# A gated cross-attention and quantized FFN block: the last row tile's FFN worked in two column halves, small VectorE blocks split, and every engine's order laid out anew

## The chip, the cores and the metric

One Trainium2 chip, one NeuronCore of it. The metric is the time on the device in microseconds (us) of one launch of the whole program. A profile gives beside it the span from the first to the last instruction.

## The reference, cut to what matters

```python
# x (4, 256, 256), ctx (4, 512, 256), mask (4, 512), w1 (1024, 256), w2 (256, 1024), f32
def xattn(q, ctx, mask):                 # q = layernorm(x)
    scores = einsum('bsd,bmd->bsm', q, ctx) / sqrt(256)
    attn = softmax(where(mask, scores, -1e30))
    return einsum('bsm,bmd->bsd', attn, ctx)      # zero if no token is valid
def bitlinear(x, w):                     # x to 8 bits by its row's maximum, w to -1, 0, 1 by its mean
    return einsum('bsd,hd->bsh', activation_quant(x), weight_quant(w))
x = x + tanh(g_xattn[0]) * xattn(layernorm(x), ctx, mask)
h = gelu(bitlinear(layernorm(x), w1))
x = x + tanh(g_ffn[0]) * bitlinear(h, w2)
```

## The kernel before, in words

The 1024 rows of x are 8 row tiles of 128 rows, two to a batch. Everything lies in SBUF; the 8 banks of PSUM are given out by tables (`SCORE_BANK`, `FFN_BANK` and so on). Each engine has one list of calls, written out by hand, and runs them strictly in that order; semaphores tell it when an operand is there. A call that waits therefore holds up all that stands behind it on its engine.

For a batch b, VectorE takes the layer norm's statistics (`ln1_stats`) and GpSimd (POOL in the profile) centres the rows (`centre1`) and raises the variance to -0.5 (`ln1_rstd`, L316 and L318). TensorE (PE) transposes the rows and the context. ScalarE (ACT) copies each transposed block out of PSUM rounded (`split_xsT_hi`, `split_cT_hi`), and VectorE (DVE) writes what the rounding left (`split_xsT_lo`, `split_cT_lo`). The scores of row tile t are three pairs of matmuls, `scores_a`, `_b` and `_c`. VectorE's `mask_and_max(t)` (L626) adds the mask and finds the row maximum, ScalarE's `exp(t)` follows, and `transpose_E`, `split_ET_hi`, `split_ET_lo` and `readout_a`, `_b`, `_c` give the readout. VectorE's `add_readout` (L672) makes x1 and `ln2_stats` (L679, L682) its statistics.

From there on each row tile is on its way through the FFN. GpSimd centres (`centre2`, L332) and makes rstd (`ln2_rstd`, L338 and L340); VectorE's `row_absmax`, `quant1_scales` give the scale; GpSimd quantizes (`quant1`, L344) and makes a descale (`hidden_descale`, L352). PE transposes the 8-bit rows, ScalarE copies them out (`copy_q1T`), `hidden(t)` is 4 matmuls of 512 columns, `gelu(t)` (L525) writes a row tile of 128x1024 into one of four buffers of h. VectorE finds the row maximum (`hidden_absmax`, L725) and its reciprocal (`quant2_scales`, L730); GpSimd quantizes 128x1024 (`quant2`, L371) for row tiles 0 to 6, and VectorE does it for row tile 7 (`quant2_last`, L736); PE transposes 4 blocks (L966), ScalarE copies 128x1024 out (`copy_q2T`, L532), `ffn_out` is 8 matmuls (L974), VectorE's `add_ffn` (L742) adds x1, and SyncE (SP) stores.

The weights have a chain of their own: ScalarE's `weight_abs(0)` and `(1)` (L497) sum |w1| and |w2| by row, PE's `sum_weight_abs` over rows, VectorE's `weight_mean(i)` (L704 to L713) gives `w_mean`, `w_inv` and a constant, ScalarE quantizes w1 (`quant_w1`) and GpSimd w2 (`quant_w2`, L364, which waits for `w_inv` of w2), SP moves both with transposing DMAs (`move_w1` L269, `move_w2` L274), and VectorE (`copy_w1T`, L718) and ScalarE (`copy_w2T`, L509) widen them. `hidden(0)` waits for both halves of w1T.

GpSimd's other large item is `split_c_lo(b)` (L327), a subtraction over 128x1024. At the start PE runs `WARM` matmuls on zeros (`warm_up`, L846) and some `keep_warm` (L849).

Of the kernel before, what the change touches and what calls it, by code (L numbers as in the profile page):

```python
# [48 lines left out]
def gated_block(nc, x, ctx_in, mask, g_xattn, g_ffn, w1, w2, out):  # L49
# [11 lines left out]
    WARM = 10  # L61

    with ExitStack() as stack:
# [242 lines left out]
        def _(pool):  # L306
# [86 lines left out]
            quant1(0)
            hidden_descale(0)
            ln2_rstd(1)
            quant1(1)
# [751 lines left out]
```

## Time and profile before

| | us |
|---|---|
| median of 3 runs | 65.64 |
| the three runs | 64.07, 65.64, 66.01 |
| the profiled execution, its own time | 64.31 |
| the span in the profile | 62.5 |
| time around the span | 1.8 |

In the span PE is busy 56.1 us, DVE 51.6, ACT 50.4 and POOL 43.1. A busy count leaves out the small pauses between an engine's instructions, so an engine with many small instructions is fuller than its count says. A timeline gives the start and the length of each instruction; as instructions of one engine overlap by some hundredths, the time that one costs is read from its start to the next one's start.

### The profile page before, as it was taken

The page shows a single profiled execution, that of the slowest core. Times are in us where ns is not written, and L with a number is a line of the kernel's source. Part 1 is how long each engine was busy: PE and PEld are TensorE (multiplying, and loading weights), DVE is VectorE, ACT ScalarE, POOL GpSimd, SP SyncE. Part 2 cuts the span into 40 slices and gives each one's busy share as a digit, 9 for nine tenths or more (in the row PEclk, how much of TensorE's full clock was granted, in tenths as well). Part 3 has the DMA queues.
Part 4 walks back from the last instruction along what each step waited for, and adds up shares of the span by engine and source line. Part 5 has one row for each costly group of instructions (what it writes and reads, how often), then busy time and mean ns, then how long its engine had stood idle before and what let it go on. Part 6 is the DMA issues. An engine that isn't in the chain of part 4 may idle for free.

```text
span 62.5 us, 1266 instructions
## 1 busy us (share of the span) xinstructions
PE 56.1 (90%) x382; PEld 43.0 (69%) x382; DVE 51.6 (83%) x152; ACT 50.4 (81%) x79; POOL 43.1 (69%) x74
## 2 busy tenths in 40 slices
PE   2999999999999999999999999999995299989920
PEld 0336866898989988897889856894641158769810
DVE  3129696649999999999999999999989999999530
ACT  0442999979999999999997997935988999999200
POOL 4000787892039749889888999898989998898000
PEclk9999999999999999999999999999999999999999
DMA  0799999999800008405800000000000002003742
GB/s 0 244 329 412 232 415 371 373 398 402 342 5 10 0 5 158 94 0 112 145 0 0 10 0 0 0 0 0 5 0 0 0 0 84 0 10 93 248 168 84
DMA packets 7115, 7.42 MB, mean 119 GB/s; under 512 B 3524, under 2 KB 5572, under 8 KB 7108
## 3 DMA queue, kind: packets, MB, share of 16 engines
q1 hardware_dynamic: 6816, 6.82, 33.7%
q10 hardware_dynamic: 292, 0.52, 2.5%
q8 instruction: 3, 0.05, 0.4%
q14 instruction: 4, 0.03, 0.2%
HBM read 5.51 MB, written 1.05 MB: 105 GB/s over the span
## 4 chain that ended last, share of the span: by engine, by line
DVE 51%; PE 26%; issue 9%; POOL 9%; DVEq 0%; POOLq 0%
DVE absmax L725 10%; PE psum L846 7%; DVE E L626 6%; DVE cT_lo L648 6%; DVE ET_lo L653 6%; PE psum L974 6%; POOL q L371 4%; DVE x L672 3%; DVE stats L679 3%; DVE absmax L686 3%; PE psum L859 2%; PE psum L849 2%; DVE qscale L696 2%; PE psum L889 2%; DVE readout_scale L666 2%
## 5 line engine op out<-in xcount | busy, mean ns | idle before, releaser
L725 DVE TENSOR_REDUCE absmax<-h 128x1 f32<-128x1025 f32 x8 | 9.7, 1214 | 0.0
L327 POOL TENSOR_TENSOR c_lo<-c_sb,c_hi 128x1024 fp32r<-128x1024 f32 x4 | 9.6, 2388 | 0.0
L532 ACT ACTIVATE q2T<-psum 128x1024 bf16<-128x1024 int8 x8 | 7.8, 1039 | 1.8 <-PE psum L966 1.7
L322 POOL TENSOR_SCALAR xs<-x_sb,mv 128x256 f32<-128x256 f32 x6 | 2.8, 480 | 9.2 <-DVE mv L612 9.2
L525 ACT ACTIVATE h<-psum,descale 128x1024 f32<-128x1024 f32 x8 | 8.8, 1120 | 0.4 <-POOL q L371 0.2
L371 POOL TENSOR_SCALAR q<-h,qscale 128x1024 int8<-128x1024 f32 x7 | 7.8, 1114 | 0.4
L974 PE MATMUL psum<-w2T,q2T 128*128 128x256 bf16 x64 | 8.0, 273 | 0.0
L955 PE MATMUL psum<-w1T,q1T 128*128 128x512 bf16 x32 | 7.7, 380 | 0.1
L626 DVE CUSTOM_DVE_ANT_0 E<-psum,mask_bias,rstd 128x512 f32<-128x512 f32 x8 | 6.0, 744 | 1.8 <-PE psum L903 1.3
L974 PEld LDWEIGHTS psum<-w2T,q2T 128*128 128x128 bf16 x64 | 6.0, 98 | 0.8
L485 ACT ACTIVATE E<-E,neg_max 128x512 f32<-128x512 f32 x8 | 5.9, 738 | 0.4 <-DVE neg_max L626 0.4
L889 PE MATMUL psum<-cT_hi,xsT_hi 128*128 128x512 f32 x16 | 5.7, 438 | 0.1
L931 PE MATMUL psum<-c_hi,ET_lo 128*128 128x256 f32 x32 | 5.3, 287 | 0.2 <-DVE ET_lo L653 0.2
L653 DVE TENSOR_TENSOR ET_lo<-psum,ET_hi 128x512 fp32r<-128x512 f32 x8 | 5.4, 681 | 0.0
L846 PE MATMUL psum<-warm 128*128 128x512 bf16 x10 | 4.2, 610 | 1.2 <-DVE warm L745 1.2
L896 PE MATMUL psum<-cT_hi,xsT_lo 128*128 128x512 f32 x16 | 5.3, 412 | 0.0
L903 PE MATMUL psum<-cT_lo,xsT_hi 128*128 128x512 f32 x16 | 5.3, 410 | 0.0
L919 PE MATMUL psum<-c_hi,ET_hi 128*128 128x256 f32 x32 | 5.2, 285 | 0.0
L492 ACT ACTIVATE ET_hi<-psum 128x512 fp32r<-128x512 f32 x8 | 4.9, 615 | 0.3 <-PE psum L910 0.3
L609 DVE BATCH_NORM_STATS2 stats<-x_sb 128x6 f32<-128x256 f32 x8 | 3.0, 415 | 2.5 <-DMA x_sb<-in_x_dram 2.5
L925 PE MATMUL psum<-c_lo,ET_hi 128*128 128x256 f32 x32 | 5.0, 278 | 0.0
L955 PEld LDWEIGHTS psum<-w1T,q1T 128*128 128x128 bf16 x32 | 2.8, 98 | 3.1 <-DVE x L672 0.3
(85 smaller groups left out, 144.3 us busy)
## 6 DMA issues: line engine op xcount, KB each, us to landing
w_sb<-in_L_ffn_w_dram SPq DMA_DIRECT2D x2, 1024.0 KB, 10.8
c_sb<-in_ctx_dram SPq DMA_DIRECT2D x3, 512.0 KB, 7.3
x_sb<-in_x_dram SPq DMA_DIRECT2D x4, 256.0 KB, 5.3
out_dram<-x1c SPq DMA_DIRECT2D x8, 128.0 KB, 1.8
c_sb<-in_ctx_dram ACTq DMA_DIRECT2D x2, 256.0 KB, 4.1
mask_sb<-in_mask_BxS_bk_dram SPq DMA_DIRECT2D x1, 256.0 KB, 6.2
w1m<-w1q SPq DMA_TRANSPOSE x2, 3.5
w2m<-w2q SPq DMA_TRANSPOSE x2, 2.7
```

What stands on the lines that cost most here:

```text
L327: pool.tensor_tensor(c_lo[:, b % 2, :, :], c_sb[:, b, :, :], c_hi[:, b % 2, :, :].bitcast(F32), ALU.subtract).then_inc(c_lo_ok, 1)
L371: pool.tensor_scalar(q2[:, t % HBUF, :], h[:, t % HBUF, 0:H], qscale2[:, t:t + 1], QMAX, ALU.mult, ALU.mult).then_inc(q2_ok, 1)
L485: act.activation(E[:, t % EBUF, :], E[:, t % EBUF, :], ACT.Exp, bias=neg_max[:, t:t + 1], scale=-1.0, accum_out=row_sum[:, t:t + 1]).then_ ...
L525: act.activation(h[:, t % HBUF, 0:H], psum[:, n:n + 2, :].rearrange("p a n -> p (a n)"), ACT.Gelu, scale=descale1[:, t:t + 1]).then_inc(ge ...
L532: act.activation(q2T[:, t % HBUF, :].rearrange("p (g i r) -> p g i r", i=2, r=P), pairs(psum[:, Q2_BANK[t], 0:H // 4]), ACT.Copy).then_inc ...
L626: dve.tensor_tensor_reduce(out=E[:, t % EBUF, :], in0=psum[:, SCORE_BANK[t], :], in1=mask_bias[:, t // RT, :], scale=rstd1[:, t:t + 1], sc ...
L653: dve.tensor_tensor(ET_lo[:, t % EBUF, :], psum[:, PROB_BANK[t], :], ET_hi[:, t % EBUF, :].bitcast(F32), ALU.subtract).then_inc(ET_lo_ok, 1)
L725: dve.tensor_reduce(absmax2[:, t:t + 1], h[:, t % HBUF, :], AX.X, ALU.max, apply_absolute_value=True).then_inc(absmax2_ok, 1)
L846: pe.matmul(psum[:, WARM_BANK, :], warm[:, 0:P], warm[:, :], start=True, stop=True)
L889: pe.matmul(psum[:, SCORE_BANK[t], :], xsT_hi[:, b % 2, k, rows], cT_hi[:, b % 2, k, :], start=(k == 0), stop=False)
L955: last = pe.matmul(psum[:, HIDDEN_BANKS[t] + n, :], q1T[:, k, t, :], w1T[:, k, n * BANK:(n + 1) * BANK], start=(k == 0), stop=(k == KD - 1))
L974: last = pe.matmul(psum[:, FFN_BANK[t], 0:D], q2T[:, t % HBUF, j * P:(j + 1) * P], w2T[:, j, :], start=(j == 0), stop=(j == HT - 1))
```

## The change

- The FFN of row tile 7 is cut into two halves of 512 columns, up to the last transposes: `hidden_last(n)`, `gelu_last(n)`, `absmax_last(n)` (the maximum of the first half is left in a spare column of h, that of the second half takes it in), `quant2_last(n)`, `transpose_q2_last(n)`. The copy out of PSUM is shared: ScalarE takes the first half (`copy_q2T_last`), VectorE the second (`copy_q2T_dve`). `ffn_last(n)` is 4 matmuls a half.
- `readout_scales` is cut into `batch_gate`, `invert_sums` and `readout_scales`, and `quant1_scales` into `invert_absmax1`, `quant1_scales` and `invert_qscale1`, so that other work stands between a small operation and the one that reads its result.
- Waits that an earlier wait covers are dropped on DVE, PE and POOL.
- `WARM` goes from 10 to 8; the six `keep_warm` matmuls stay. ScalarE loads the Gelu table by a call of its own (`load_gelu`) behind `copy_q1T(0)`.
- The order on every engine and the tables of PSUM banks are new.

```diff
-    WARM = 10
+    WARM = 8
-        HIDDEN_BANKS = (6, 2, 0, 6, 3, 0, 3, 5)
+        HIDDEN_BANKS = (6, 4, 6, 4, 6, 4, 4)
+        LAST_BANK = (0, 7)
-        FFN_BANK = (2, 0, 7, 2, 1, 0, 6, 0)
+        FFN_BANK = (3, 2, 1, 6, 4, 0, 4, 1)
...
+            move_w2(0)
             move_w1(0)
-            move_w2(0)
+            move_w2(1)
             move_w1(1)
-            move_w2(1)
...
                 pool.wait_ge(absmax2_ok, t + 1)
-                pool.wait_ge(k2_ok, 1)
+                if t == 0:
+                    pool.wait_ge(k2_ok, 1)
...
+            def gelu_last(n):
+                t = NT - 1
+                act.wait_ge(hidden_mm, t + 1 + n)
+                if n == 0:
+                    act.wait_ge(descale1_ok, t + 1)
+                    act.wait_ge(q2_ok, t - HBUF + 1)
+                act.activation(h[:, t % HBUF, n * BANK:(n + 1) * BANK], psum[:, LAST_BANK[n], :], ACT.Gelu,
+                               scale=descale1[:, t:t + 1]).then_inc(gelu_ok, 1)
...
+            def absmax_last(n):
+                t = NT - 1
+                dve.wait_ge(gelu_ok, t + 1 + n)
+                if n == 0:
+                    dve.tensor_reduce(h[:, t % HBUF, H + 1:H + 2], h[:, t % HBUF, 0:BANK], AX.X, ALU.max,
+                                      apply_absolute_value=True).then_inc(half_max_ok, 1)
...
-            def quant2_last():
+            def quant2_last(n):
                 t = NT - 1
-                dve.wait_ge(qscale2_ok, t + 1)
-                dve.wait_ge(q2_tr, t - HBUF + 1)
-                dve.tensor_scalar(q2[:, t % HBUF, :], h[:, t % HBUF, 0:H], qscale2[:, t:t + 1], QMAX, ALU.mult, ALU.mult)\
-                    .then_inc(q2_last_ok, 1)
+                cols = slice(n * BANK, (n + 1) * BANK)
...
+            def copy_q2T_dve():
+                t = NT - 1
+                dve.wait_ge(q2_tr, t + 2)
+                dve.wait_ge(ffn_mm, t - HBUF + 1)
+                dve.tensor_copy(q2T[:, t % HBUF, BANK:H].rearrange("p (g i r) -> p g i r", i=2, r=P),
+                                pairs(psum[:, LAST_Q2_BANK[1], 0:BANK // 4])).then_inc(q2T_dve_ok, 1)
...
+            def ffn_last(n):
+                t = NT - 1
+                pe.wait_ge((q2T_ok, q2T_dve_ok)[n], (t + 1, 1)[n])
+                for j in range(HT // 2 * n, HT // 2 * (n + 1)):
+                    last = pe.matmul(psum[:, FFN_BANK[t], 0:D], q2T[:, t % HBUF, j * P:(j + 1) * P], w2T[:, j, :],
+                                     start=(j == 0), stop=(j == HT - 1))
```

What stands on POOL from the last `centre1` (`xs`) to the third `split_c_lo` (`c_lo`), before (`w2q` is `quant_w2`, `x1c` is `centre2`, `q` is `quant1`):

```order
L322 TENSOR_SCALAR xs<-x_sb,mv 128x256 x2
L327 TENSOR_TENSOR c_lo<-c_sb,c_hi 128x1024
L364 TENSOR_SCALAR w2q<-w_sb,w_inv 128x1024
L332 TENSOR_SCALAR x1c<-x,mv 128x256
L364 TENSOR_SCALAR w2q<-w_sb,w_inv 128x1024
L332 TENSOR_SCALAR x1c<-x,mv 128x256
L316 TENSOR_SCALAR var<-mv 128x2
L318 TENSOR_TENSOR rstd<-var,power 128x2
L338 TENSOR_SCALAR var<-mv 128x2
L340 TENSOR_TENSOR rstd<-var,power 128x2
L327 TENSOR_TENSOR c_lo<-c_sb,c_hi 128x1024
```

The same place on POOL in the changed kernel:

```order
L331 TENSOR_TENSOR c_lo<-c_sb,c_hi 128x1024
L326 TENSOR_SCALAR xs<-x_sb,mv 128x256 x2
L336 TENSOR_SCALAR x1c<-x,mv 128x256 x2
L370 TENSOR_SCALAR w2q<-w_sb,w_inv 128x1024
L342 TENSOR_SCALAR var<-mv 128x2
L344 TENSOR_TENSOR rstd<-var,power 128x2
L370 TENSOR_SCALAR w2q<-w_sb,w_inv 128x1024
L320 TENSOR_SCALAR var<-mv 128x2
L322 TENSOR_TENSOR rstd<-var,power 128x2
L348 TENSOR_SCALAR q<-x1c,qscale 128x2x128 x2
L331 TENSOR_TENSOR c_lo<-c_sb,c_hi 128x1024
```

Both `centre2` of batch 0 now stand ahead of `quant_w2(0)`, and both `quant1` of batch 0 ahead of the third `split_c_lo`.

On DVE, the rows around `copy_w1T(0)` (`w1T`) before (`cT_lo` is the last `split_cT_lo`, `absmax` is `row_absmax(0)`, `x` is `add_readout`):

```order
L633 TENSOR_TENSOR xsT_lo<-psum,xsT_hi 128x512
L648 TENSOR_TENSOR cT_lo<-psum,cT_hi 128x512
L718 TENSOR_SCALAR w1T<-w1m 128x4x2x128
L626 ISA E,neg_max<-psum,mask_bias,rstd 128x512
L626 ISA neg_max 128x1
L648 TENSOR_TENSOR cT_lo<-psum,cT_hi 128x512
L686 TENSOR_REDUCE absmax<-x1c 128x2
```

And around `copy_w1T(0)` in the changed kernel:

```order
L696 TENSOR_SCALAR readout_scale<-inv_sum,gate 128x1 x2
L673 TENSOR_TENSOR cT_lo<-psum,cT_hi 128x512
L703 SCALAR_TENSOR_TENSOR x<-psum,readout_scale,x_sb 128x256 x2
L754 TENSOR_SCALAR w1T<-w1m 128x4x2x128
L710 BN_STATS stats<-x 128x6 x2
L713 BN_AGGR mv<-stats 128x2 x2
L690 RECIPROCAL inv_sum<-row_sum 128x2
L678 TENSOR_TENSOR ET_lo<-psum,ET_hi 128x512
```

The copy now stands behind `row_absmax(0)`, the last `split_cT_lo` and both `add_readout` of batch 1, directly ahead of `ln2_stats(1)`.

The end of PE's list, from `transpose_q2(6)` on, before:

```order
L966 MATMUL psum<-ident,q 128x128 x4
L974 MATMUL psum<-w2T,q2T 128x256 x8
L966 MATMUL psum<-ident,q 128x128 x4
L974 MATMUL psum<-w2T,q2T 128x256 x24
L63 UNCONDITIONAL_BRANCH
```

And in the changed kernel (L1037 and L1046 are the last row tile's transposes and matmuls):

```order
L1072 MATMUL psum<-ident,q 128x128 x4
L1081 MATMUL psum<-w2T,q2T 128x256 x8
L1037 MATMUL psum<-ident,q 128x128 x2
L1081 MATMUL psum<-w2T,q2T 128x256 x8
L1037 MATMUL psum<-ident,q 128x128 x2
L1081 MATMUL psum<-w2T,q2T 128x256 x8
L1046 MATMUL psum<-w2T,q2T 128x256 x8
L63 UNCONDITIONAL_BRANCH
```

The four transposes of row tile 7 are now two pairs with `ffn_out(5)` between them; the matmuls behind `transpose_q2(6)` are 32 in both.

## Rows read from the trace of the kernel before

**Rows 1.** The stretch 22.75 to 55.68 us: length; busy us (instructions) of PE, PEld, DVE, ACT, POOL.
```profile
22.75:55.68 32.93, 30.41 (x217) 23.07 (x215) 31.76 (x92) 30.04 (x45) 30.39 (x48) 1.00 0.14 29
```
**Rows 2.** POOL's timeline, 18 to 34 us: start, length, line, operation, idle before and releaser.
```profile
22.75 1.12 POOL L364 TENSOR_SCALAR w2q<-w_sb,w_inv 128x1024 int8<-128x1024 f32 x1 [1.31 <-DVE w_inv L708]
23.85 0.48 POOL L332 TENSOR_SCALAR x1c<-x,mv 128x256 f32<-128x256 f32 x1
...
25.40 0.48 POOL L332 TENSOR_SCALAR x1c<-x,mv 128x256 f32<-128x256 f32 x1
25.97 0.19 POOL L316 TENSOR_SCALAR var<-mv 128x2 f32<-128x2 f32 x1
...
27.31 0.89 POOL L340 TENSOR_TENSOR rstd<-var,power 128x2 f32<-128x2 f32 x1
28.17 2.39 POOL L327 TENSOR_TENSOR c_lo<-c_sb,c_hi 128x1024 fp32r<-128x1024 f32 x1
30.81 0.48 POOL L344 TENSOR_SCALAR q<-x1c,qscale 128x256 int8<-128x256 f32 x1 [0.25 <-DVE qscale L696]
...
33.67 0.72 POOL L332 TENSOR_SCALAR x1c<-x,mv 128x256 f32<-128x256 f32 x1
```
**Rows 3.** POOL's timeline, 54 to 58 us.
```profile
54.56 1.12 POOL L371 TENSOR_SCALAR q<-h,qscale 128x1024 int8<-128x1024 f32 x1
55.77 1.75 POOL L358 TENSOR_SCALAR descale<-absmax,k 128x1 f32<-128x1 f32 x5
```
**Rows 4.** The timeline of the tail, PE and ACT, 53 to 62.5 us.
```profile
53.35 4.94 ACT L532 ACTIVATE q2T<-psum 128x1024 bf16<-128x1024 int8 x5
55.74 0.40 PE L966 MATMUL psum<-ident,q 128*128 128x128 f16 x4 [0.22 <-POOL q L371]
...
57.07 2.78 PE L974 MATMUL psum<-w2T,q2T 128*128 128x256 bf16 x24
```
**Rows 5.** DVE's timeline: the row maximum of tile 1, `w_inv` of w2, the last addition.
```profile
13.30 0.75 DVE L626 CUSTOM_DVE_ANT_0 E<-psum,mask_bias,rstd 128x512 f32<-128x512 f32 x1 [1.30 <-PE psum L903]
...
22.48 0.17 DVE L708 RECIPROCAL w_inv<-w_mean 128x1 f32<-128x1 f32 x1
...
59.89 0.48 DVE L742 SCALAR_TENSOR_TENSOR x1c<-psum,descale,x 128x256 f32<-128x256 f32 x1 [0.39 <-PE psum L974]
```
**Rows 6.** Groups of instructions: count | busy us, mean ns of one | idle before.
```profile
L648 DVE TENSOR_TENSOR cT_lo<-psum,cT_hi 128x512 fp32r<-128x512 f32 x6 | 4.0, 678 | 0.0
...
L846 PE MATMUL psum<-warm 128*128 128x512 bf16 x10 | 4.2, 610 | 1.2 <-DVE warm L745 1.2
...
L679 DVE BATCH_NORM_STATS2 stats<-x 128x6 f32<-128x256 f32 x8 | 3.0, 412 | 0.0
```
**Rows 7.** PE's timeline, two pairs of a score tile's six matmuls.
```profile
14.33 0.70 PE L889 MATMUL psum<-cT_hi,xsT_hi 128*128 128x512 f32 x2
14.87 0.62 PE L896 MATMUL psum<-cT_hi,xsT_lo 128*128 128x512 f32 x2
```
**Rows 8.** DVE's timeline around `quant1_scales(1)`, 36 to 37 us.
```profile
36.31 0.15 DVE L692 RECIPROCAL inv_absmax<-absmax 128x2 f32<-128x2 f32 x1
36.56 0.33 DVE L696 TENSOR_SCALAR qscale<-rstd,inv_absmax 128x1 f32<-128x1 f32 x2
```
**Rows 9.** DVE's copies of w1T and its quantization of row tile 7, and POOL at that moment.
```profile
27.24 0.42 DVE L718 TENSOR_SCALAR w1T<-w1m 128x1024 bf16<-128x1024 int16 x1
33.69 0.44 DVE L718 TENSOR_SCALAR w1T<-w1m 128x1024 bf16<-128x1024 int16 x1
55.80 0.75 DVE L736 TENSOR_SCALAR q<-h,qscale 128x1024 int8<-128x1024 f32 x1
...
55.77 0.82 POOL L358 TENSOR_SCALAR descale<-absmax,k 128x1 f32<-128x1 f32 x1
```
**Rows 10.** SP's timeline, the first transposing DMAs, and how long those of w1 take to land.
```profile
22.54 1.32 SPq L269 DMA_TRANSPOSE w1m<-w1q  x1
...
w1m<-w1q SPq DMA_TRANSPOSE x2, 3.5
```

More of the change, by code:

```diff
@@ L380, in _ @@
             centre1(5)
+            split_c_lo(0)
             ln1_rstd(2)
-            split_c_lo(0)
+            split_c_lo(1)
             centre1(6)
             centre1(7)
-            split_c_lo(1)
+            centre2(0)
+            centre2(1)
             quant_w2(0)
-            centre2(0)
+            ln2_rstd(0)
             quant_w2(1)
-            centre2(1)
             ln1_rstd(3)
-            ln2_rstd(0)
+            quant1(0)
+            quant1(1)
             split_c_lo(2)
[L393 to L396, printed above, removed]
             centre2(2)
             centre2(3)
+            ln2_rstd(1)
             split_c_lo(3)
             quant1(2)
+            hidden_descale(0)
             quant1(3)
@@ L403, in _ @@
             centre2(4)
+            centre2(5)
             ln2_rstd(2)
-            centre2(5)
             quant2(0)
+            quant1(4)
             descale_ffn(0)
-            quant1(4)
             quant1(5)
             hidden_descale(2)
+            quant2(1)
             centre2(6)
@@ L413, in _ @@
             ln2_rstd(3)
-            quant2(1)
+            descale_ffn(1)
             quant1(6)
@@ L586, in _ @@
             gelu(1)
+            copy_w2T(1)
+            gelu(2)
             copy_q2T(0)
-            gelu(2)
             copy_q1T(2)
             gelu(3)
+            copy_q2T(1)
             gelu(4)
@@ L593, in _ @@
             copy_q1T(3)
-            copy_q2T(1)
             copy_q2T(2)
             gelu(6)
-            gelu(7)
+            gelu_last(0)
             copy_q2T(3)
+            gelu_last(1)
             copy_q2T(4)
@@ L825, in _ @@
             hidden_absmax(5)
+            add_ffn(1)
             quant2_scales(5)
@@ L941, in transpose_q1, with hidden_last, transpose_q2_last @@
                 last.then_inc(q1_tr, 1)
+            def hidden_last(n):
+                t = NT - 1
+                for k in range(KD):
+                    last = pe.matmul(psum[:, LAST_BANK[n], :], q1T[:, k, t, :], w1T[:, k, n * BANK:(n + 1) * BANK],
+                                     start=(k == 0), stop=(k == KD - 1))
+                last.then_inc(hidden_mm, 1)
+            def transpose_q2_last(n):
+                t = NT - 1
+                pe.wait_ge(q2_last_ok, n + 1)
+                dst = psum[:, LAST_Q2_BANK[n], :].bitcast(F16)
+                for g in range(BANK // (2 * P)):
+                    last = pe.transpose(dst[:, g * P:(g + 1) * P],
+                                        q2[:, t % HBUF, n * BANK + 2 * P * g:n * BANK + 2 * P * (g + 1)].bitcast(F16),
+                                        ident16[:, :])
+                last.then_inc(q2_tr, 1)
+            def ffn_last(n):
+                t = NT - 1
+                pe.wait_ge((q2T_ok, q2T_dve_ok)[n], (t + 1, 1)[n])
+                for j in range(HT // 2 * n, HT // 2 * (n + 1)):
+                    last = pe.matmul(psum[:, FFN_BANK[t], 0:D], q2T[:, t % HBUF, j * P:(j + 1) * P], w2T[:, j, :],
+                                     start=(j == 0), stop=(j == HT - 1))
+                if n == 1:
+                    last.then_inc(ffn_mm, 1)
             def sum_weight_abs(i):
-                pe.wait_ge(ones_ok, 1)
                 pe.wait_ge(w_abs_ok, i + 1)
```

377 lines of the change are left out of this document (214 added, 163 removed).

## The prediction

> **What bounds the kernel now.** I read the stretches first, then the timelines of POOL, PE and DVE, and last the groups of instructions. By its busy count POOL is the least loaded engine of the four. But from 22.75 us, where it gets `w_inv` of w2, to 55.68 us, where it ends `quant2(6)`, it is busy for 30.39 of 32.93 us [rows 1]. Most of the rest is pauses of about 0.1 us between short instructions, which a busy count leaves out: from the start of the second `centre2` at 25.40 to the next instruction at 25.97 is 0.57 us for one of 0.48 [rows 2]. The largest wait for another engine in this stretch is 0.25 us, at 30.81 for a scale of VectorE, of which some 0.15 is more than the usual pause [rows 2]. DVE is busy 31.76 us in the same stretch [rows 1]; it is as full, but its rows wait for nothing the profile can name, and its work reaches POOL in time. So I take POOL as the engine that sets 55.68.
>
> From there PE sets the end. It gets row tile 6 from POOL (54.56 plus 1.12 is 55.68) and starts its transposes at 55.74 [rows 3, 4]. Behind them stand 8 matmuls, the transposes of row tile 7, and 24 matmuls from 57.07 on, ending at about 59.85; DVE's last addition starts at 59.89, and the span ends with its store at 62.5 [rows 4, 5]. From 55.74 to 59.89 is 4.15 us of PE without a hole. ScalarE's last five copies run from 53.35 to 58.29 [rows 4], ahead of the last eight matmuls, so they are not the bound.
>
> At the other end, POOL has idled 1.31 us when it starts at 22.75, and it starts because DVE's `w_inv` comes at 22.65 (22.48 plus 0.17) [rows 2, 5]. The time thus splits: until w_inv is there, s = 22.75; POOL's chain, 32.93; PE's tail, 4.21 to the last addition; and 2.6 to the end of the span. 22.75 + 32.93 + 4.21 + 2.61 = 62.5; with 1.8 around it, 64.31.
>
> **Term 1, when the chain starts.** In the new order VectorE does more before `weight_mean(1)`. Before, 9.35 us pass from `mask_and_max(1)` at 13.30 to w_inv at 22.65 [rows 5]. Into this piece come `split_xsT_lo(3)`, 0.60 (as a `cT_lo` of the same size: 678 ns less an overlap of 0.08), `ln2_stats(0)`, 0.82 for two statistics and some 0.05 to 0.1 for the two small ones behind them (412 ns each [rows 6]), and two small instructions, 0.2: +1.65. Out of it go one `cT_lo`, 0.60, and the copy and product of the gates, 0.3: -0.9. The stall between a reciprocal and the product that reads it goes once. That stall is 36.56 - 36.31 = 0.25 less the 0.08 that a reciprocal costs with something else behind it: 0.17 [rows 8]. New is a wait. `mask_and_max(2)` now stands right behind `mask_and_max(1)` and one `cT_lo`, 0.68 + 0.60 = 1.28 of work, while PE needs for tile 2 two sets of four transposes and three pairs of matmuls. The pairs cost 0.54 each (14.33 to 14.87) [rows 7], 1.6 together, and eight transposes some 0.7: 2.3. So DVE idles 1.0. What is behind it there is everything for batch 0's readout. Together 9.35 + 1.65 - 0.9 - 0.17 + 1.0 = 10.9.
>
> It starts earlier: DVE waited 1.30 for PE at 13.30 [rows 5], and of PE's list the two matmuls of the gates (0.3) are now done before the first scores. Two warm-up matmuls fewer are at most 2 x 0.42 = 0.84 (4.2 us for ten [rows 6]), but the transposes behind them need the context's first half, which was there when the ten were through and may have been there little earlier; they and what follows may also run at the lower clock. The ten starts are 0.42 us apart, which is 512 columns at 1.2 GHz, the lower of the two levels. I take 0.3 for it, bounds -0.2 (a loss, if the transposes run at half speed) and +0.84. So `mask_and_max(1)` at 12.7 (11.9 to 13.2), w_inv at 12.7 + 10.9 = 23.6, and POOL at 23.7. Bounds 22.75 (the front gains its full 0.84) and 24.4. Term 1: +0.95, from 0.0 to +1.65.
>
> **Term 2, the length of POOL's chain.** Both `centre2` of batch 0 move ahead of `quant_w2(0)`, into a wait: -0.48 - 0.57 = -1.05 [rows 2]. The same instructions otherwise stand there up to `quant2(6)`: two weights, six more centrings, five rstd, two c_lo, eight quant1, four pairs of descales, three descales of the FFN and seven quant2. The real wait at 30.81 goes, -0.15, since both `quant1` of batch 0 now come two rstd later. Two centrings of batch 2 that stood apart are now a pair, -0.1. Waits dropped on POOL are worth between 0 and 0.1 each for five calls; I take 0.1 in all. Term 2: -1.4, from -1.9 to -1.0. It assumes that nothing new makes POOL wait. I looked at the nearest: `quant1(6)` needs `row_absmax(3)`, which needs `centre2(7)` and then `ln2_rstd(3)`, now behind `quant2(1)`; `descale_ffn(1)` (0.26 and a pause) stands there to cover it, and two scales of DVE are as long. `quant2(5)` and `(6)`: by a count along DVE's list their scales come some 0.6 us ahead of POOL.
>
> **Term 3, the tail.** Behind `transpose_q2(6)` PE has the same four transposes and 32 matmuls as before, in another cutting, so 4.15 remains. The halves make the last row tile ready earlier, but PE reaches it no earlier. ScalarE saves half a copy (4.94 / 5 / 2 = 0.5 [rows 4]) and pays the fixed part of one more gelu; DVE pays one more reduction, quantization and a copy of 512 columns, together about 1.0, in a stretch where it waited for PE before each of its last three additions (0.39 before the last [rows 5]). None of this is on the path; if the cover is gone, the price is that of DVE's copy, up to 0.6. New waits (for `add_ffn(2)` to `(4)`) hold PE's `ffn_out(6)` and all behind it, if DVE is late; by the same count DVE is there 0.2 to 0.5 us ahead. Term 3: 0, from -0.1 to +0.6.
>
> **Term 4, all other edits: 0.** The split scales save DVE some 0.17 + 0.25 for each batch, and an extra instruction between a reduction and its reciprocal 0.1 for some tiles, about 1.5 in all after 23 us, but POOL's chain hides it. The Gelu table's load moves into ScalarE's slack: `gelu(0)` now waits for `hidden_descale(0)`, which stands behind the fourth c_lo.
>
> The sum is +0.95 - 1.4 + 0 = -0.45. Against the profiled execution: 64.31 - 0.45 = 63.9. That execution lies low among the four times known (64.07, 64.31, 65.64, 66.01). I set the forecast against their middle, 64.98, since a median of new runs falls anywhere among such times: 64.98 - 0.45, about 64.5.
>
> **Where DVE and POOL meet.** Three rows show POOL lengthened while DVE runs a fast copy. `rstd` takes 0.89 at 27.31 while w1T is written from 27.24; a `centre2` takes 0.72 instead of 0.48 at 33.67, with w1T from 33.69; and a `descale` of 0.26 takes 0.82 at 55.77, with the quantization of row tile 7 from 55.80 [rows 2, 9]. In all three POOL paid, and DVE's copies kept 0.42 and 0.44. None shows a DVE copy that comes when POOL is well inside a long instruction. The change makes just this. SP now issues `move_w2(0)` first, and that waits for `quant_w2(0)`, s + 1.12. `move_w1(0)` is issued 1.3 later and lands 3.5 after that [rows 10]: s + 5.9. POOL starts the third c_lo at s + 5.4 (two weights 2.2, two rstd 2.2, two quant1 1.0) and runs it 2.39 [rows 2], to s + 7.8. So `copy_w1T(0)` cannot come before c_lo has begun, and DVE gets to it near its landing, while before it ran at 27.24, ahead of c_lo at 28.17. Bounds of its cost: 0 to DVE, or the remainder of c_lo, 1.9. I take 0, the nearest rows being three in which DVE did not wait.
>
> The Trainium skill, on its page "SBUF — State Buffer" (section "Who interferes with whom"), says that VectorE in its two-port modes and GpSimd share one pair of ports, which the one that begins first keeps for its whole instruction while the other stands still. The three rows agree that one blocks the other, at 0.19 to 0.56 us; by the rule DVE's copy would now wait for the end of c_lo, and that is rival A.
>
> **Rival A, slower: w1T is caught behind c_lo.** If POOL's c_lo holds DVE, `copy_w1T(0)` ends at s + 7.8 + 0.35 instead of s + 6.3. `ln2_stats(1)` stands directly behind it; its first result comes 0.75 later, at s + 8.9. POOL, done with c_lo at s + 7.8, needs it at once for `centre2(2)` and idles 1.1 us on the path. The second copy meets the fourth c_lo, and its delay of up to 0.4 may add to it through `hidden(0)`. The time is -0.45 + 1.1 + 0 to 0.5, so +0.65 to +1.15 against before, 65.9. For it: the landing time is tied to POOL's own chain, so that the meeting is nearly sure. Against it: no row shows DVE waiting. It decides as soon as the copy's length exceeds about 1.2 us, the slack that mv of batch 1 has.
>
> **Rival B, faster: the front gives what it can.** If the context is there early, DVE's wait at `mask_and_max(2)` is short, and POOL's chain starts at 22.8 instead of 23.7, the sum is -1.4 less some of the pauses, -1.6: 63.4. For it: DVE waited 1.30 for PE early on [rows 5]. Against it: scores c of tile 2 cannot be done before two score tiles are through PE.
>
> **Rival C, slower: an engine of the middle or the tail is late.** The single place is `quant2(6)`: if `gelu(6)`, whose `hidden(6)` now waits for `gelu(5)` (one pair of banks), comes over 0.6 us later than I count, POOL and then PE wait for it; price 0.5 to 1.5 us, 65.9.
>
> **How the numbers follow.** Chances: forecast 0.45, A 0.25, B 0.20, C 0.10. About 2%, 1.3 us, is what a measurement of this kernel can tell from no change. Of the forecast's 0.45 I count 0.09 as faster by over 2% (its own range is -1.6 to +0.4), 0.34 within and 0.02 slower; of A 0.15 within and 0.10 slower; of B 0.17 faster and 0.03 within; of C 0.03 within and 0.07 slower. That gives 0.26, 0.55 and 0.19. The range runs from B with a low median (62.8) to A with a high one (66.4).
>
> **What would show it right or wrong.** Right: POOL with under 0.5 us of waits between its first w2q and `quant2(6)`, w2q starting at 23.3 to 24.2, 4.1 to 4.3 us from the last full q2 transposes to the last addition. Wrong by A: a w1T of DVE that takes over 1 us and a wait of `x1c` on `mv` of 1 us behind the third c_lo. Wrong by B: w2q starts before 23.0. Term 3 is wrong if the last addition comes under 3.9 us after `transpose_q2(6)`, or if PE waits for q2T or for an `add_ffn`. The whole is wrong if POOL idles over 1 us in its chain for something I called covered, or if the tail begins with another engine than POOL.

## The result, and the profile of the changed kernel

The changed kernel is slower: 65.91 us median of 4 runs (65.58 to 66.28) against 65.0 for the kernel before (64.07 to 66.01). The ratio is 1.0247, 95% interval 1.0204 to 1.0289. The forecast was a small gain, -0.45 us, and a median of about 64.5. That the measured time lies inside the range says little; the sign was wrong. The executions of the kernel before fall in two groups, 64.0 to 64.7 and 65.6 to 66.2, and the ratios compare undisturbed ones, so the time to hold against 65.91 is the lower group (65.91 / 1.0247 is 64.3), not the middle of four, 64.98, from which the forecast started.

The profiled execution took 65.96 us with a span of 64.2, against 64.31 and 62.5: +1.65. It is read in the same three places as before. First POOL's timeline in the changed kernel, from the start of the chain to its first long wait and the second one, and at its end:

```profile
24.12 1.12 POOL L370 TENSOR_SCALAR w2q<-w_sb,w_inv 128x1024 int8<-128x1024 f32 x1 [0.60 <-DVE w_inv L744]
...
28.67 0.93 POOL L348 TENSOR_SCALAR q<-x1c,qscale 128x256 int8<-128x256 f32 x2
29.57 2.40 POOL L331 TENSOR_TENSOR c_lo<-c_sb,c_hi 128x1024 fp32r<-128x1024 f32 x1
33.11 0.95 POOL L336 TENSOR_SCALAR x1c<-x,mv 128x256 f32<-128x256 f32 x2 [1.14 <-DVE mv L713]
...
35.08 2.39 POOL L331 TENSOR_TENSOR c_lo<-c_sb,c_hi 128x1024 fp32r<-128x1024 f32 x1
...
39.87 0.66 POOL L357 TENSOR_SCALAR descale<-inv_qscale,rstd,k 128x1 f32<-128x1 f32 x2 [0.68 <-DVE inv_qscale L734]
...
55.90 1.12 POOL L377 TENSOR_SCALAR q<-h,qscale 128x1024 int8<-128x1024 f32 x1
```

The chain starts at 24.12 (22.75 before, [rows 2]) and ends at 57.02 (55.68, [rows 3]). It is 32.90 us long, as long as before, though two centrings have left it. The reader sees where they went: a wait of 1.14 behind the third c_lo and one of 0.68 before a pair of descales, neither of which [rows 2] have. The same stretch by busy time (length; PE, PEld, DVE, ACT, POOL), to be held against [rows 1]:

```profile
24.12:57.02 32.90, 29.09 (x209) 21.94 (x208) 31.57 (x86) 29.27 (x43) 29.06 (x46) 1.00 0.15 33
```

POOL's busy time is 1.33 lower than before and the stretch no shorter. DVE's is about as high as before, with six instructions fewer. Its timeline, 29 to 38 us, shows on what:

```profile
29.20 0.87 DVE L703 SCALAR_TENSOR_TENSOR x<-psum,readout_scale,x_sb 128x256 f32<-128x256 f32 x2
29.98 2.27 DVE L754 TENSOR_SCALAR w1T<-w1m 128x1024 bf16<-128x1024 int16 x1
32.17 0.74 DVE L710 BATCH_NORM_STATS2 stats<-x 128x6 f32<-128x256 f32 x2
32.83 0.29 DVE L713 BATCH_NORM_AGGREGATE mv<-stats 128x2 f32<-128x6 f32 x2
...
37.04 0.72 DVE L754 TENSOR_SCALAR w1T<-w1m 128x1024 bf16<-128x1024 int16 x1
```

The copy w1T takes 2.27 us where it took 0.42 [rows 9]. It begins 0.41 after c_lo and ends at 32.25, 0.28 after c_lo's end at 31.97. Nothing stands there as a wait: the profile shows the instruction as begun, and just long. The second copy, at 37.04, takes 0.72 and ends at 37.76, 0.29 after the fourth c_lo's end at 37.47. Behind the first stand the statistics of batch 1, and POOL, free since 31.97 and waiting for them, starts at 33.11, 0.86 after the copy's end.

DVE's front, its row maxima of tiles 1 and 2 and `w_inv` of w2:

```profile
13.05 0.74 DVE L651 CUSTOM_DVE_ANT_0 E<-psum,mask_bias,rstd 128x512 f32<-128x512 f32 x1
...
15.25 0.75 DVE L651 CUSTOM_DVE_ANT_0 E<-psum,mask_bias,rstd 128x512 f32<-128x512 f32 x1 [0.85 <-PE psum L982]
...
23.85 0.17 DVE L744 RECIPROCAL w_inv<-w_mean 128x1 f32<-128x1 f32 x1
```

Held against [rows 5]: the wait of 1.30 at tile 1 is gone, one of 0.85 at tile 2 has come, and w_inv is 1.37 later. Last, PE's tail and DVE's last addition:

```profile
57.16 0.38 PE L1072 MATMUL psum<-ident,q 128*128 128x128 f16 x4 [0.30 <-POOL q L377]
57.38 1.04 PE L1081 MATMUL psum<-w2T,q2T 128*128 128x256 bf16 x8
...
60.23 1.04 PE L1046 MATMUL psum<-w2T,q2T 128*128 128x256 bf16 x8
```
```profile
61.30 0.48 DVE L799 SCALAR_TENSOR_TENSOR x1c<-psum,descale,x 128x256 f32<-128x256 f32 x1 [0.27 <-PE psum L1046]
```

From 57.16 to 61.30 is 4.14 (4.15 before, [rows 4, 5]). So of the 1.65: +1.37 start, -0.03 chain, +0.07 from POOL's last full quantization to the last addition (4.28 against 4.21), and +0.24 that lies behind the last addition, in the store and around the span. This is one execution against one. By the ratios of this run and of a_again below, the loss is 1.4 to 1.6 us, and part of the +1.37 and all of the +0.24 are within what executions of one kernel differ by; both are taken up under term 1 and in the last section.

### The profile page after: what moved, and what is told of

It reads as the page before. It is cut to its first block, busy times and chain, and to the rows that moved or that the text cites. A ratio compares the mean times of both kernels' runs of the same rounds, so it can differ in the third digit from the quotient of the medians.

```text
span 64.2 us, 1225 instructions
## 1 busy us (share of the span) xinstructions
PE 56.1 (87%) x380; PEld 43.2 (67%) x380; DVE 53.6 (83%) x155; ACT 50.5 (79%) x81; POOL 42.6 (66%) x74
## 3 DMA queue, kind: packets, MB, share of 16 engines
HBM read 5.51 MB, written 1.05 MB: 102 GB/s over the span
## 4 chain that ended last, share of the span: by engine, by line
PE 48%; POOL 21%; DVE 17%; issue 9%; DVEq 0%
POOL q L377 9%; PE psum L922 6%; PE psum L974 5%; PE psum L982 4%; PE psum L966 4%; PE psum L942 4%; PE psum L1081 4%; DVE w1T L754 4%; POOL descale L357 3%; POOL q L348 3%; POOL x1c L336 3%; PE psum L935 3%; PE psum L989 3%; PE psum L925 3%; DVE x L703 3%
## 5 line engine op out<-in xcount | busy, mean ns | idle before, releaser
L762 DVE TENSOR_REDUCE absmax<-h 128x1 f32<-128x1025 f32 x7 | 8.4, 1207 | 0.0
L531 ACT ACTIVATE h<-psum,descale 128x1024 f32<-128x1024 f32 x7 | 7.7, 1111 | 0.3 <-PE psum L1064 0.3
L554 ACT ACTIVATE q2T<-psum 128x1024 bf16<-128x1024 int8 x7 | 7.0, 1041 | 0.8 <-PE psum L1072 0.8
L1081 PE MATMUL psum<-w2T,q2T 128*128 128x256 bf16 x56 | 7.1, 272 | 0.0
L1064 PE MATMUL psum<-w1T,q1T 128*128 128x512 bf16 x28 | 6.9, 379 | 0.1
L336 POOL TENSOR_SCALAR x1c<-x,mv 128x256 f32<-128x256 f32 x8 | 3.8, 479 | 4.7 <-DVE mv L713 4.5
L1081 PEld LDWEIGHTS psum<-w2T,q2T 128*128 128x128 bf16 x56 | 5.2, 98 | 0.7
L999 PEld LDWEIGHTS psum<-c_hi,ET_hi 128*128 128x128 f32 x32 | 4.6, 189 | 1.5 <-DVE neg_max L651 1.2
L1006 PEld LDWEIGHTS psum<-c_lo,ET_hi 128*128 128x128 f32 x32 | 4.6, 189 | 0.4
## 6 DMA issues: line engine op xcount, KB each, us to landing
w_sb<-in_L_ffn_w_dram SPq DMA_DIRECT2D x2, 1024.0 KB, 10.9
```

The source lines that it names most:

```text
L531: act.activation(h[:, t % HBUF, 0:H], psum[:, n:n + 2, :].rearrange("p a n -> p (a n)"), ACT.Gelu, scale=descale1[:, t:t + 1]).then_inc(ge ...
L554: act.activation(q2T[:, t % HBUF, :].rearrange("p (g i r) -> p g i r", i=2, r=P), pairs(psum[:, Q2_BANK[t], 0:H // 4]), ACT.Copy).then_inc ...
L762: dve.tensor_reduce(absmax2[:, t:t + 1], h[:, t % HBUF, 0:H + 1], AX.X, ALU.max, apply_absolute_value=True).then_inc(absmax2_ok, 1)
L999: pe.matmul(psum[:, READOUT_BANK[t], 0:D], ET_hi[:, t % EBUF, j * P:(j + 1) * P], c_hi[:, (t // RT) % 2, j, :], start=(j == 0), stop=False)
L1006: pe.matmul(psum[:, READOUT_BANK[t], 0:D], ET_hi[:, t % EBUF, j * P:(j + 1) * P], c_lo[:, (t // RT) % 2, j, :], start=False, stop=False)
L1064: last = pe.matmul(psum[:, HIDDEN_BANKS[t] + n, :], q1T[:, k, t, :], w1T[:, k, n * BANK:(n + 1) * BANK], start=(k == 0), stop=(k == KD - 1))
```

## The experiments

The theory after this reading was rival A: the copy w1T is caught behind POOL's c_lo, and all that moved on the chain comes from there. The rivals were that the chain is long for another reason (VectorE too full in any order, or ScalarE), that the copy is long because its data come late from the DMA, that the front or the warm-up loses the time, and that the tail's halves do.

**b_w1t_late: the kernel before, with its first copy moved to where it meets c_lo.**

```diff
             split_cT_lo(3, 0)
-            copy_w1T(0)
             mask_and_max(5)
...
             row_absmax(0)
+            copy_w1T(0)
             add_readout(2)
```

> The kernel before with copy_w1T(0) alone moved on VectorE, from ahead of mask_and_max(5) to behind row_absmax(0), so that it comes when GpSimd's third c_lo (28.17 to 30.56 there) is under way. Theory L (a w1T copy that comes inside a c_lo waits for its end): the copy, due at about 29.1, lasts until about 30.6 + 0.3, so 1.7 to 1.9 us instead of 0.42; VectorE is late by 1.4 and GpSimd pays nothing of the 0.19 that it paid; the whole is 0.5 to 1.3 us slower than before. Rival M (the long copy in the changed kernel has another cause, such as late data from its DMA counted into the instruction): the copy lasts 0.42 to 0.5, GpSimd's c_lo at most 0.2 more, and the time is that of before.

Measured: 65.54 us median of 4, ratio 1.0174 (1.0122 to 1.0226). Nothing else of the change is in this kernel. POOL's timeline:

```profile
27.68 2.41 POOL L327 TENSOR_TENSOR c_lo<-c_sb,c_hi 128x1024 fp32r<-128x1024 f32 x1
31.67 0.48 POOL L344 TENSOR_SCALAR q<-x1c,qscale 128x256 int8<-128x256 f32 x1 [1.58 <-DVE qscale L696]
```

and DVE's:

```profile
28.21 0.68 DVE L686 TENSOR_REDUCE absmax<-x1c 128x2 f32<-128x512 f32 x1
28.80 1.58 DVE L718 TENSOR_SCALAR w1T<-w1m 128x1024 bf16<-128x1024 int16 x1
```

The copy takes 1.58 and ends at 30.38, 0.29 after c_lo. Late data are not the cause: the transposing DMA of this half is issued at 22.19 and takes 3.3 to 3.6 to land, so the data lie there three microseconds before the copy starts. POOL's wait for a scale, 0.25 before [rows 2], is 1.58. The chain, 22.46 to 56.58 in its trace, is 34.12 long against 32.93. So one copy of 0.42, placed inside a c_lo, makes the old kernel 1.1 us slower by the ratio.

**a_w1t_scalar: the changed kernel, with both copies on ScalarE.**

```diff
+            def copy_w1T(c):
+                act.wait_ge(w1_moved[c], 16)
+                act.activation(w1T[:, :, 4 * P * c:4 * P * (c + 1)].rearrange("p k (j n) -> p j k n", j=4),
+                               w1m[:, c, :, :].rearrange("p (j k) n -> p j k n", k=KD), ACT.Sign)\
+                    .then_inc(w1T_ok, 1)
...
             copy_w2T(0)
+            copy_w1T(0)
             split_ET_hi(5)
+            copy_w1T(1)
             exp(6)
...
             add_readout(3)
-            copy_w1T(0)
             ln2_stats(1)
...
             quant1_scales(1)
-            copy_w1T(1)
```

> The changed kernel with both w1T copies on ScalarE (Sign, as w2T), ahead of split_ET_hi(5) and of exp(6). Theory L: VectorE's 2.27 and 0.72 go, POOL's wait of 1.14 at centre2(2) falls under 0.3 and its 0.68 at the descale under 0.4; the time falls by 1.2 to 2.0 us, to 63.9 to 64.7, ratio to before 0.985 to 1.00. Rival M (the new order's later start of POOL's chain, 24.12 against 22.75, costs it all, and the waits behind are what POOL would lose anyway): 65.5 to 66.

Measured: 64.53 median of 10 (64.18 to 64.86), ratio 1.0031 (0.9997 to 1.0066). POOL's timeline:

```profile
28.91 2.41 POOL L331 TENSOR_TENSOR c_lo<-c_sb,c_hi 128x1024 fp32r<-128x1024 f32 x1
31.44 0.95 POOL L336 TENSOR_SCALAR x1c<-x,mv 128x256 f32<-128x256 f32 x2
...
38.35 0.66 POOL L357 TENSOR_SCALAR descale<-inv_qscale,rstd,k 128x1 f32<-128x1 f32 x2 [0.55 <-DVE inv_qscale L742]
```

The wait of 1.14 is gone and the time with it. There is a wait at the descales still, 0.55, and one of 0.42 before a quantization at 36.23. Here they have another source: ScalarE carries two copies of 1.04 us each, and DVE waits 1.60 for an `exp` behind them.

**a_w1t_placed and a_placed_again: the changed kernel, with the copies on VectorE where POOL runs short instructions.** SP moves w1 ahead of w2, so that the first half is there in time.

```diff
-            move_w2(0)
             move_w1(0)
-            move_w2(1)
+            move_w2(0)
             move_w1(1)
+            move_w2(1)
...
             readout_scales(1)
+            copy_w1T(0)
             split_cT_lo(3, 1)
...
             add_readout(3)
-            copy_w1T(0)
             ln2_stats(1)
...
             readout_scales(2)
+            copy_w1T(1)
             mask_and_max(6)
...
             quant1_scales(1)
-            copy_w1T(1)
```

> The changed kernel with move_w1 ahead of move_w2 on SP and the w1T copies on VectorE where POOL runs no c_lo: the first ahead of split_cT_lo(3, 1), at about 28.6, where POOL begins quant1(0), the second ahead of mask_and_max(6). Theory L: copies of 0.42 to 0.6, POOL's own instruction at that moment up to 0.3 longer, time 64.1 to 64.8. Rival M: 65.5 to 66.

> a_w1t_placed once more, which had no interval. Theory: 63.8 to 64.5, ratio 0.993 to 1.003, so 2% under the changed kernel of the same call. Rival (other parts of the new order cost as much as the copies): ratio over 1.01.

Measured: 64.81 median of 4 (63.75 to 65.32), too wide for a ratio; so the same kernel was run again, beside the changed kernel unaltered: 64.13 median of 12, ratio 0.9973 (0.994 to 1.0006). DVE's timeline in the first of the two:

```profile
27.98 0.42 DVE L754 TENSOR_SCALAR w1T<-w1m 128x1024 bf16<-128x1024 int16 x1
...
31.45 0.42 DVE L754 TENSOR_SCALAR w1T<-w1m 128x1024 bf16<-128x1024 int16 x1
```

and POOL's:

```profile
23.58 1.12 POOL L370 TENSOR_SCALAR w2q<-w_sb,w_inv 128x1024 int8<-128x1024 f32 x1 [0.42 <-DVE w_inv L744]
...
28.14 1.05 POOL L348 TENSOR_SCALAR q<-x1c,qscale 128x256 int8<-128x256 f32 x2
29.16 2.40 POOL L331 TENSOR_TENSOR c_lo<-c_sb,c_hi 128x1024 fp32r<-128x1024 f32 x1
31.67 1.01 POOL L336 TENSOR_SCALAR x1c<-x,mv 128x256 f32<-128x256 f32 x2
...
53.77 1.12 POOL L377 TENSOR_SCALAR q<-h,qscale 128x1024 int8<-128x1024 f32 x1
```

The copies cost 0.42 each, and POOL pays 0.12 in the pair of quantizations (1.05 for 0.93) and 0.06 in the pair of centrings (1.01 for 0.95). POOL waits for nothing in the chain, which runs from 23.58 to 54.89: 31.31 us. The prediction said 31.5. And 31.31 + 1.14 + 0.68 - 0.12 - 0.06 = 32.95, the 32.90 of the changed kernel: to within about 0.1 us (part of each wait is the usual pause) the two waits are all that separates the chains. The time of this execution, 64.70, is no shorter for it, since 5.53 us pass from its last addition at 59.17 to its end, against 4.42 before; SyncE waited 2.3 for the output's DMA, against 1.4, and why is not known. In the second of the two runs it is 4.78, and the time 64.20.

**a_again: the changed kernel, unaltered, on the chip of that second run.**

> The changed kernel unaltered, beside the others on one chip: 65.5 to 66.2, ratio 1.02 to 1.03.

Measured: 65.65 median of 6, ratio 1.0216 (1.0183 to 1.025). Beside a_placed_again, 64.13, the copies' place is worth 1.5 us, and undoing it takes back the whole loss. In the traced execution the first copy takes 2.31 and POOL waits 1.14 and 0.67: the meeting does not hang on one trace.

**a_warm10: the changed kernel with ten warm-up matmuls.**

```diff
-    WARM = 8
+    WARM = 10
```

> The changed kernel with ten warm-up matmuls again. In its trace the first context's transposes ran from 4.67 with 1.08 for four, at the lower clock, and cT_hi started 0.09 earlier than before. Theory: the two matmuls gave nothing, so ten cost -0.2 to +0.2 us, 65.7 to 66.1. Rival: the earlier start is worth what it saves in full, so ten are 0.4 to 0.8 slower.

Measured: 66.15 median of 4 (65.03 to 67.31), ratio 1.0162 (1.0007 to 1.0317). The interval holds the changed kernel's 1.0247 and nearly reaches 1. Its first four transposes took 1.06, as slow as the 1.08 of the changed kernel, and row maximum 1 came at 13.57. Inconclusive; taken up again below.

**b_no_clo3: does POOL set the pace at all?** The kernel before without the last `split_c_lo`; the readout of batch 3 takes the low parts of batch 1's context in its place.

```diff
             centre2(3)
-            split_c_lo(3)
             quant1(2)
...
-                pe.wait_ge(c_lo_ok, t // RT + 1)
+                pe.wait_ge(c_lo_ok, min(t // RT + 1, 3))
```

> The kernel before without split_c_lo(3), GpSimd's 2.38 us item at 34.83 (the readout of batch 3 then takes the low parts of batch 1's context; only that is left out). If GpSimd alone sets the pace from 22.75 to 55.68, the end comes up to 2.4 us earlier. If VectorE is equally full there, as its 31.76 busy of 32.93 say, GpSimd finds its scales not ready (qscale1(2) comes at 36.9, it would be there at 34.9) and the gain is only 0.3 to 0.9 us: 63.4 to 64.0 for runs at the lower end.

Measured: 64.10, 64.17, 66.01 and 66.17, ratio 0.9971 (0.9902 to 1.004). POOL's timeline, where c_lo is missing and at the chain's end:

```profile
37.51 0.94 POOL L344 TENSOR_SCALAR q<-x1c,qscale 128x256 int8<-128x256 f32 x2 [2.02 <-DVE qscale L695]
...
39.60 0.48 POOL L332 TENSOR_SCALAR x1c<-x,mv 128x256 f32<-128x256 f32 x1 [0.52 <-DVE mv L681]
...
55.20 1.12 POOL L371 TENSOR_SCALAR q<-h,qscale 128x1024 int8<-128x1024 f32 x1
```

2.4 us of work are taken from POOL, and it waits 2.54 us for VectorE in these two places. The chain, 23.38 to 56.32, is 32.94 long: unchanged. The traced execution is that of 66.01, so its time says nothing: its chain starts 0.63 later than before, and PE's granted clock was 0.67 from 50 to 53 us and 0.79 from there to 56.32. The chain can be read even so, for POOL does not wait in that stretch: from the pair of quantizations at 43.48 to the end are 12.84 us, and 12.83 before (42.85 to 55.68). POOL's list is full, but VectorE's is just as long, and shortening POOL's alone is worth nothing that the ratio can tell.

**b_tail: the kernel before, with the last row tile in halves and the shared copy, and nothing else of the change.** It takes all new functions of the diff (`hidden_last` to `ffn_last`); the lists of DVE and PE at the end become:

```diff
+LAST_BANK = (5, 6)
+LAST_Q2_BANK = (5, 4)
...
             add_ffn(3)
             add_ffn(4)
+            copy_q2T_dve()
             add_ffn(5)
...
+            transpose_q2_last(1)
             ffn_out(6)
             pe.wait_ge(y_ok, 6)
-            ffn_out(7)
+            ffn_last(0)
+            ffn_last(1)
```

> The kernel before with only the last row tile's FFN in halves and the shared copy, its order otherwise kept. Theory (PE's 32 matmuls behind quant2(6) set the tail): from the start of transpose_q2(6) to the last addition 4.1 to 4.3 as before (4.15), time within 0.3 us of before. Rival (the halves shorten the tail, since a copy of 1.0 is halved and the last tile is ready earlier): 0.5 us or more faster. Second rival: the extra instructions on VectorE and ScalarE delay quant2(6), 0.3 slower.

Measured: 64.58, 64.72, 66.52 and 66.56, ratio 1.0051 (0.9978 to 1.0124). PE's timeline and DVE's, at the end:

```profile
57.76 1.04 PE L1044 MATMUL psum<-w2T,q2T 128*128 128x256 bf16 x8
59.10 1.05 PE L1008 MATMUL psum<-w2T,q2T 128*128 128x256 bf16 x8 [0.31 <-DVE x1c L783]
```
```profile
57.96 0.69 DVE L777 CAST q2T<-psum 128x512 bf16<-128x512 int8 x1
58.57 0.87 DVE L783 SCALAR_TENSOR_TENSOR x1c<-psum,descale,x 128x256 f32<-128x256 f32 x2
60.19 0.48 DVE L783 SCALAR_TENSOR_TENSOR x1c<-psum,descale,x 128x256 f32<-128x256 f32 x1 [0.75 <-PE psum L1008]
```

From `transpose_q2(6)` at 55.55 to 60.19 is 4.64, half a microsecond more than 4.15. Eight such matmuls take 0.88 from start to start, so the last set was due at 58.64 and starts 0.46 late. PE waits because the last `ffn_out` writes into a bank that an addition must have read, and that addition now stands behind VectorE's copy of 0.69. In the changed kernel, which has other banks for the last additions, this wait is not there. The halves gain nothing in either.

**c_early_winv and c_early_again: a_w1t_placed, with w2's scale earlier.**

```diff
             weight_mean(0)
+            weight_mean(1)
             split_xsT_lo(3)
             invert_sums(1)
-            weight_mean(1)
             batch_gate(2)
...
             transpose_xs(3)
+            sum_weight_abs(1)
             pe.wait_ge(x1_ok, 1)
...
             scores_a(5)
-            sum_weight_abs(1)
             scores_b(4)
```

> a_w1t_placed with the sum of |w2| on PE ahead of transpose_E(2) and weight_mean(1) right behind weight_mean(0). There GpSimd's first w2q started at 23.58, waiting 0.42 for w_inv. Theory (the start of GpSimd's chain moves the end with it): w2q at 23.2 to 23.3, time 0.2 to 0.4 under a_w1t_placed. Rival (the chain has slack behind): no change.

> c_early_winv once more, the same kernel, for a firmer interval. Theory: 63.6 to 64.2, ratio to before 0.985 to 0.998, the whole gain of the changed kernel's order without the meeting of w1T and c_lo. Rival: the first result was luck of a few executions, 0.995 to 1.005.

Measured: 64.02 median of 4, ratio 0.9945 (0.9871 to 1.0019), and, run again, 64.01 median of 12, ratio 0.9933 (0.9894 to 0.9972). POOL's timeline in the first:

```profile
22.24 0.94 POOL L336 TENSOR_SCALAR x1c<-x,mv 128x256 f32<-128x256 f32 x2 [3.40 <-DVE mv L713]
23.16 1.12 POOL L370 TENSOR_SCALAR w2q<-w_sb,w_inv 128x1024 int8<-128x1024 f32 x1
...
53.61 1.12 POOL L377 TENSOR_SCALAR q<-h,qscale 128x1024 int8<-128x1024 f32 x1
```

w2q starts without a wait, right behind the centrings, 0.42 earlier than in a_w1t_placed, yet the chain ends only 0.16 earlier: it is 31.57 long, for 31.31. (The front of this execution was the later one, row maximum 1 at 12.70 for 12.29.) This version is 0.7% faster than the kernel before and 2.8% (1.0216 against 0.9933) than the changed one. From a_placed_again (0.9973) and from c_best below (0.9926) the intervals do not separate it.

**c_best: c_early_winv, with one small POOL instruction moved behind the last full quantization.**

```diff
             quant2(5)
-            descale_ffn(2)
             quant2(6)
+            descale_ffn(2)
             descale_ffn(3)
```

> c_early_winv with descale_ffn(2) behind quant2(6), so that quant2(6) starts 0.35 earlier on GpSimd. Theory: last addition 0.3 earlier than in c_early_winv, 58.3 to 58.9 in the trace against 59.89 of before; time 62.8 to 63.6, ratio 0.98 to 0.99 to before. Rival: VectorE's additions, which now wait for that descale, hold its quantization of row tile 7, and nothing is won.

Measured: 64.41 median of 4 (63.82 to 65.02), ratio 0.9926 (0.9858 to 0.9994). Timelines of POOL, DVE and PE:

```profile
53.43 1.12 POOL L377 TENSOR_SCALAR q<-h,qscale 128x1024 int8<-128x1024 f32 x1 [0.16 <-DVE qscale L767]
...
55.01 0.48 DVE L799 SCALAR_TENSOR_TENSOR x1c<-psum,descale,x 128x256 f32<-128x256 f32 x1 [0.29 <-POOL descale L364]
...
56.23 0.27 PE L1037 MATMUL psum<-ident,q 128*128 128x128 f16 x2 [0.26 <-DVE q L786]
```

Of the 0.36 taken from POOL's chain 0.32 stays: it runs from 23.30 to 54.55, 31.25 us for 31.57. The last addition comes at 59.28 all the same, not before the 59.01 of c_early_winv: 4.73 behind the chain's end, for 4.28. This is the rival that the expectation named. An addition on VectorE waits 0.29 for the descale that was moved, VectorE's quantization of row tile 7 stands behind that addition, and PE waits 0.26 for it. What POOL won the tail lost.

**c_early_warm10: c_early_winv with ten warm-up matmuls.**

```diff
-    WARM = 8
+    WARM = 10
```

> c_early_winv with ten warm-up matmuls instead of eight, beside c_early_again. Theory: the two matmuls hardly hold the front up (cT_hi started 5.79 against 5.88), so 0 to 0.3 us slower. Rival: with ten the clock is up before the first transposes, and it is 0 to 0.4 faster. Second rival: the two matmuls are worth their full length, 0.6 to 0.8 slower, as a_warm10's wide spread allows.

Measured: 64.18 median of 12, ratio 0.9949 (0.9898 to 1.0), beside 0.9933 for eight on the same chip: no difference can be told. The lowest time is 63.53 for both. The two traced executions, 64.48 with ten and 63.85 with eight, differ from the front on: row maximum 1 at 13.35 and 12.68.

## Why the prediction was wrong, point by point

**The step that failed** is "Where DVE and POOL meet": "I take 0, the nearest rows being three in which DVE did not wait." The place, the time and the order of the two instructions were right (c_lo from s + 5.4, which came at s + 5.45; the copy near its landing at s + 5.9, which came at s + 5.86), and the bound was right too: the remainder of c_lo, 1.9. Measured: 1.85 more for the copy, that is the whole bound. In the three rows [rows 2, 9] the two had begun within 0.07 us of each other, DVE first in one and POOL in two; they could not speak for a copy that comes 0.4 us into a POOL instruction of 2.4, and the text said that none of them showed it. Choosing the end next to them was the fault: three cases of starts at nearly the same moment are no evidence on a late arrival.

By the rule of the Trainium skill's page "SBUF — State Buffer", section "Who interferes with whom", VectorE should have stood still until GpSimd's instruction was through. The traces agree: three such copies end 0.28, 0.29 and 0.29 us after the c_lo that they met. For nearly equal starts they do not show who is first: in the two rows in which POOL began 0.02 and 0.03 earlier by the recorded starts, it was POOL that paid.

**Rival A** had 0.25 and was what happened, at the price worked out for it: POOL was to idle 1.1 at `centre2(2)`, and idled 1.14. It is shown from both sides: made in the old kernel (1.0174), and taken away from the changed one in two ways (1.0031 and 0.9973, for 1.0247 and 1.0216). Its second part, up to 0.4 through the second copy, was measured as a wait of 0.68 at the descales. That wait goes in a_w1t_placed. VectorE runs without a gap from the second copy at 37.04 to the `inv_qscale` at 39.64 for which POOL waits, so the copy's extra 0.30 (0.72 for 0.42) is in the 0.68, by an estimate from these rows; the other 0.38 is VectorE's lateness from before that copy, and that it all comes from the first meeting is not shown. The total for A, +0.65 to +1.15, came short of +1.65 by term 1 and the end of the span. That A's own time, 65.9, meets the 65.91 is luck: it was counted from 64.98, not from 64.3.

**Term 1** (+0.95, 0.0 to +1.65) measured +1.37 in the pair of profiled executions. The working held inside: from the row maximum of tile 1 to w_inv of w2 10.97 us pass (13.05 to 24.02; 10.9 in the sum), and the new wait at tile 2 was 0.85 (1.0). Its beginning was 0.35 late, 13.05 for 12.7. That is one execution's lateness. PE's first timeline of the changed kernel:

```profile
1.18 3.60 PE L922 MATMUL psum<-warm 128*128 128x512 bf16 x8 [1.18 <-DVE warm L802]
4.67 1.08 PE L950 MATMUL psum<-ident,c_sb 128*128 128x128 f32 x4
```

and of a_w1t_placed, with the same eight:

```profile
1.17 3.36 PE L922 MATMUL psum<-warm 128*128 128x512 bf16 x8 [1.17 <-DVE warm L802]
4.57 0.63 PE L950 MATMUL psum<-ident,c_sb 128*128 128x128 f32 x4
```

The four transposes take 1.08 in one execution and 0.63 in the other, and row maximum 1 comes at 13.05 and 12.29. The same kernel code up to that point thus varies by 0.76 us between executions, nearly the 0.84 that the two matmuls are long. All eight traces of the new order with eight warm-up matmuls have row maximum 1 between 12.29 and 13.05, 12.65 on average, so the 12.7 was right and the 0.35 is chance. The two traces with ten have 13.57 and 13.35, later than any of the eight; the times of a_warm10 and c_early_warm10 show no cost of the two matmuls that can be told from the noise. The chain starts at 23.44 to 24.12 in the five traces with eight in which w2's scale stands as in the changed kernel, and at 22.46 to 23.38 in the four of the old order. The medians, 23.67 and 22.62, are 1.05 apart, close to the +0.95.

**Term 2** (-1.4, giving 31.5) was right under its own condition, "that nothing new makes POOL wait": 31.31 without the meeting, 32.90 with it. The condition was where rival A sat.

**Term 3** (0) was right: 4.15 became 4.14 (and 4.14 in a_w1t_placed, 55.03 to 59.17). The halves bring nothing, since PE is full there. b_tail showed that the cover I named is thin: with other banks, VectorE's copy costs PE half a microsecond.

**Term 4** (0, since "POOL's chain hides it") rests on the premise that POOL sets the pace, and that was half right. b_no_clo3 shows VectorE's list to be equally long: what is taken from POOL alone turns into waits for DVE. So VectorE's savings of about 1.5 us are not hidden decoration; the gain of 1.6 in a_w1t_placed probably needed them beside the two centrings. How much each brought was not tried. The premise did not turn the sign, but it explains why a delay on DVE went through to the end: beyond the little that `mv` of batch 1 had (the copy was 1.85 late, POOL idled 1.14) neither engine had slack to take it up.

**Rivals B and C** did not come: the chain started after 23 us in each trace of this order, and `quant2(6)` found its operands there. Without the meeting, the forecast's other terms give 64.13, ratio 0.9973: about no change, a little less than the -0.45 forecast.

## What to carry to other kernels

After any reordering, list for each copy of VectorE between two SBUF tiles which GpSimd instruction it will fall into, above all when its start is set by a DMA that GpSimd's own chain issues; a copy of 0.4 us can cost the whole rest of a GpSimd instruction, and the profile shows it as a long instruction, not as a wait. Where the nearest rows do not show the order of arrival that the change makes, do not price it by them: keep the bound that a stated rule speaks for as the likelier end. Before an engine is called the one that sets the pace, take one large instruction from it; if the time stays, a second engine is as full, and each has to be shortened together with the other.

## What the runs showed of the hardware that I had not expected

- The meeting is very unequal. When the copy comes inside c_lo, DVE pays all: 2.27, 2.31 and 1.58 us for 0.42, and c_lo keeps 2.40 and 2.41. When it falls among short POOL instructions, both pay little: in a_w1t_placed the copy keeps 0.42 and POOL pays 0.06 to 0.12 over a pair, in c_early_winv the second copy takes 0.53 and the pair of centrings 1.10 for 0.94.
- A copy released by the end of c_lo does not finish at once, but 0.28 or 0.29 us later in the three cases above, and 0.27 to 0.29 in the two meetings each of a_again and a_warm10.
- The first four transposes take 1.08 us in one execution and 0.63 in the next of the same instructions; most traces lie near one of the two, two between them (0.74 and 0.98). The warm-up matmuls start some 0.42 us apart, 512 columns at 1.2 GHz, so the slow ones are likely transposes at the lower level; when it rises differs between executions, and why was not found. What follows the last addition differs too, 4.42 to 4.79 us in thirteen traces and 5.53 in one (a_w1t_placed), without a cause that was found; the +0.24 of the changed kernel lies within that.
